# Late ternary sets: sums of absolute values on VectorE in place of ScalarE

### What does this kernel compute?

```python
def _weight_quant(w):
    s = 1.0 / jnp.clip(jnp.mean(jnp.abs(w)), 1e-05)
    return jnp.clip(jnp.round(w * s), -1.0, 1.0) / s

def _bitlinear(x, w, nw):
    xn = _rmsnorm(x, nw, BIT_EPS)
    return _act_quant(xn) @ _weight_quant(w)

def _mlp(x, wg, wd, ng, nd):
    y = _bitlinear(x, wg, ng)
    g, u = jnp.split(y, 2, axis=-1)
    return _bitlinear(jax.nn.silu(g) * u, wd, nd)
```

### Which lines change?

The sums of sets 5 to 8 are issued by VectorE, as reductions with absolute value, after `gain_hidden` (and, in one round, the probabilities) and ahead of the round's chunks; ScalarE's call at the end of the round is gone. The reduction has no scale, so the unit takes the factor 1/count, which makes it two operations of one column for a late set in place of one of two columns; the counts that others wait for follow.

```diff
+    def dve_sums(self, dve, m):
+        s = self.SLOT[m]
+        dve.wait_ge(self.loaded[s], 32 * (1 + sum(1 for a in self.SLOT[:m] if a == s)))
+        for n, (raw, w, count) in enumerate(self.parts(m)):
+            dve.tensor_reduce(self.sums[:, m, n:n + 1], raw.rearrange("p k n -> p (k n)"), AX.X, ALU.add,
+                              apply_absolute_value=True).then_inc(self.summed, 1)
...
+    def units_to(self, m):
+        return m + max(0, m - self.FRONT)
+
     def dve_round(self, dve, m, total):
         unit = self.p.units[:, m, :]
         dve.wait_ge(self.total, m + 1)
-        dve.tensor_scalar(unit, total, 1e-5, None, ALU.max).then_inc(self.united, 1)
-        dve.wait_ge(self.united, m + 1)
+        if m < self.FRONT:
+            dve.tensor_scalar(unit, total, 1e-5, None, ALU.max).then_inc(self.united, 1)
+        else:
+            for n, (raw, w, count) in enumerate(self.parts(m)):
+                dve.tensor_scalar(unit[:, n:n + 1], total[:, n:n + 1], 1.0 / count, 1e-5, ALU.mult, ALU.max).then_inc(
+                    self.united, 1)
+        dve.wait_ge(self.united, self.units_to(m + 1))
         dve.reciprocal(self.scale[:, m, :], unit).then_inc(self.scaled, 1)
...
                     if r == -2:
                         probabilities()
+                    if late(r + 6):
+                        sets.dve_sums(dve, r + 6)
                     for n in range(quota.get(r, 2)):
                         if chunks:
                             chunks.pop(0)()
...
                     if live(r):
                         take_rows(r)
-                    if late(r + 6):
-                        sets.act_sums(act, r + 6)
...
                         if j == 1:
-                            pe.wait_ge(sets.united, min(e + 6, sets.N))
+                            pe.wait_ge(sets.united, sets.units_to(min(e + 6, sets.N)))
```

### What does the profiler show before the change?

One profiled execution on the slowest core, in us unless ns is written; L12 is line 12 of the kernel. 1 busy time (PEld: TensorE's weight loads), 2 busy tenths in 40 slices (PEclk: granted clock), 3 DMA queues, 4 the chain that ended last, 5 costly groups with the idle time before them and its releaser, 6 DMA issues.

```text
span 1210.5 us, 13483 instructions
## 1 busy us (share of the span) xinstructions
PE 952.3 (79%) x4572; PEld 491.3 (41%) x4572; DVE 810.7 (67%) x1491; ACT 579.5 (48%) x962; POOL 310.9 (26%) x288
## 2 busy tenths in 40 slices
PE   6931555513324899989989998998999899999997
PEld 6931332201212444434444443444444345444443
DVE  5698876737898678597667858766785864843111
ACT  0056798544444654545465454546445434542220
POOL 2005654102302133123213312321331232121120
PEclk9999777756656999999999999999999999999999
DMA  9982653261201001200020020002001001000000
GB/s 332 386 187 89 234 171 108 79 226 37 85 18 35 18 18 43 99 9 7 28 79 1 11 86 10 1 27 79 1 18 44 9 1 53 18 1 27 9 1 35
DMA packets 50388, 82.28 MB, mean 68 GB/s; under 512 B 13909, under 2 KB 15061, under 8 KB 50320
## 3 DMA queue, kind: packets, MB, share of 16 engines
q1 hardware_dynamic: 42512, 68.78, 17.0%
q0 software_dynamic: 7808, 12.64, 3.6%
HBM read 77.15 MB, written 14.71 MB: 76 GB/s over the span
## 4 chain that ended last, share of the span: by engine, by line
PE 28%; DVE 23%; ACT 15%; issue 11%; POOL 1%; DMA 1%; DVEq 0%; ACTq 0%; POOLq 0%; SPq 0%
PE psum L1572 5%; PE psum L1571 5%; PE psum L1570 5%; DVE hidden L1175 4%; PE psum L1554 3%; PE psum L1557 3%; PE psum L1555 3%; PE psum L1590 2%; ACT L1399 2%; DVE sum_v L1134 2%; ACT silu L1399 2%; ACT inverse L1382 2%; DVE shared_u L1192 2%; ACT L1382 1%; DVE shared_factors L1199 1%
## 5 line engine op out<-in xcount | busy, mean ns | idle before, releaser
L1554 PE MATMUL psum<-xh,w_gu_h 128*128 128x512 f16 x704 | 270.6, 384 | 47.1 <-DVE hidden L1175 37.9
L1555 PE MATMUL psum<-xlo,w_gu_h 128*128 128x512 f16 x704 | 270.8, 385 | 0.0
L1074 POOL TENSOR_TENSOR hidden_l<-hidden,hidden_h 128x512 f16<-128x512 f32 x88 | 114.6, 1302 | 393.6 <-ACT hidden_h L1403 393.6
L1557 PE MATMUL psum<-xh,w_gu_l 128*128 128x512 f16 x704 | 185.2, 386 | 0.0
L1175 DVE SCALAR_TENSOR_TENSOR hidden<-psum,kd,silu 128x512 f32<-128x512 f32 x88 | 65.5, 744 | 156.8 <-ACT silu L1399 156.8
L1403 ACT ACTIVATE hidden_h<-hidden 128x512 f16<-128x512 f32 x88 | 55.5, 630 | 198.6 <-DVE hidden L1175 198.6
L1570 PE MATMUL psum<-w_d,hidden_h 128*128 128x512 f16 x352 | 133.4, 379 | 0.0
L1571 PE MATMUL psum<-w_d,hidden_h 128*128 128x512 bf16 x352 | 133.4, 379 | 0.0
L1572 PE MATMUL psum<-w_d,hidden_l 128*128 128x512 f16 x352 | 133.4, 379 | 0.0
L1554 PEld LDWEIGHTS psum<-xh,w_gu_h 128*128 128x128 f16 x704 | 69.5, 99 | 138.8 <-DVE hidden L1175 49.8
L1557 PEld LDWEIGHTS psum<-xh,w_gu_l 128*128 128x128 bf16 x704 | 70.1, 100 | 86.9 <-issue 6.6
(11 more groups left out here) (297 smaller groups left out, 1651.4 us busy)
## 6 DMA issues: line engine op xcount, KB each, us to landing
arena<-in_x SPq DMA_DIRECT2D x8, 1024.0 KB, 14.6
arena<-in_xT SPq DMA_DIRECT2D x8, 1024.0 KB, 14.5
x_ring<-in_x SPq DMA_DIRECT2D x8, 1024.0 KB, 5.6
vT<-in_ctx SPq DMA_DIRECT2D x32, 256.0 KB, 2.7
out<-hidden SPq DMA_DIRECT2D x32, 256.0 KB, 2.0
slot_rows<-arena SPq DMA_DIRECT2D x8, 768.0 KB, 3.7
w_d<-in_Wd SPq DMA_DIRECT2D x6, 512.0 KB, 13.4
w_d<-in_Wg SPq DMA_DIRECT2D x2, 1024.0 KB, 11.1
```

The lines of the kernel that those rows point to most:

```text
L1074: pool.tensor_tensor(hl[:, j, :], h[:, j % 2, :], hh[:, j, :], ALU.subtract).then_inc(hl_ready, 1)
L1554: pe.matmul(bank(2 * b + n), p.w_gu_h[:, k, a], xh[:, k, :], start=(k == 0), stop=False)
L1555: pe.matmul(bank(2 * b + n), p.w_gu_h[:, k, a], xlo[:, k, :], start=False, stop=False)
L1557: mm = pe.matmul(bank(2 * b + n), p.w_gu_l[:, k, a], xh[:, k, :], start=False, stop=(k == KH - 1))
```

### How long did it take before?

| what | value |
|---|---|
| time, median of 3 | 1214.29 us (1213.68 to 1214.71) |
| the profiled execution's own time | 1212.25 us |
| its span | 1210.5 us |
| busy, of the span | PE 952.3, DVE 810.7, ACT 579.5, POOL 310.9 us |
| busy, 135.00 to 178.18 us (43.18 us) | DVE 34.57, ACT 39.28, POOL 24.78, PE 25.95 us |
| busy, 182.88 to 251.54 us (68.66 us) | DVE 42.55, ACT 46.55, POOL 17.50, PE 35.79 us |

### What happened to the run time?

New time over old: 1.0037, so close to no change.

The changed kernel takes 1218.23 us (median of 5 runs, 1215.63 to 1221.91) against 1213.75 us (1211.45 to 1214.71) for the kernel before, here over five runs: a ratio of 1.0037, 95% interval 1.0021 to 1.0052, so 4.5 us slower. The profiled execution took 1217.59 us with a span of 1215.8 us, 5.3 us more than before.

The account below looks back on a forecast made before the run. Expert rounds were taken as bound by a chain through VectorE, ScalarE, TensorE and GpSimd; 13.6 + 0.3 - 7.4 - 3.9 = 2.6 us later, nothing after giving back the rest, led to 1216.8 us, range 1214.0 to 1219.0.

Parts of the forecast that it names:

- The first round pays its 3.4 us in full, since VectorE has no wait there.: First of the four expert rounds: VectorE had no wait to fill, so a pair of reductions costs its whole 3.4 us.
- A pair of reductions takes 3.4 us, four 13.6 us.: VectorE between rounds: 2.28 and 1.22 us for 2048 and 1024 values, 3.4 us a pair overlapped, 13.6 us for four.
- The small unit operation, split in two, adds 0.3 us over three rounds.: VectorE's unit of a late set: splitting its small operation adds about 0.3 us over three rounds.
- VectorE fills its 7.4 us of waits.: Between the rounds: VectorE's waits for ScalarE and GpSimd, 7.4 us, would be nearly all filled and come off.
- ScalarE starts the fourth rounding 3.9 us after its factors are ready, because of its sums, and these 3.9 us go too.: Last of the four rounds: factors ready near 178.95 us, used by ScalarE only at 182.88 us; these 3.9 us come off.
- The later rounds give some back.: Rounds after the first of the four: they regain part of the loss; no separate size given.
- the sum 13.6 + 0.3 - 7.4 - 3.9 = 2.6 us: End of the fourth round: reductions plus split unit, less VectorE's waits and ScalarE's late start, make it 2.6 us later.

### Why was the prediction right, and which of its terms were not?

It forecast 1216.8 us, within 1214.0 to 1219.0, with slower as the likelier side; 1218.23 us was measured, 4.5 us slower where 2.5 were forecast. The direction and the first term, what the reductions cost the first round, were right for the reason given; the terms behind it, by which the later reductions cost much and win much back, were not, and that they nearly cancelled was luck.

The main cause is the reduction of set 5, the first of the four, on VectorE. It stands ahead of the factors of expert 0 and delays them by 3.24 us (138.24 against 135.00 us), and, since VectorE has no wait in the whole stretch, the unit of set 5, the clipped mean made from its sums, by as much (145.08 against 141.84 us). TensorE waits for that unit with expert 0's down matmuls (those with its second matrix), before and after, and starts them 3.30 us later (145.35 against 142.05 us). The long idle times ahead of that, 6.15 us on ScalarE and 5.15 us on TensorE in place of 0.87, are seen first but end before that wait does. With set 5 alone moved to VectorE the kernel was 0.34% slower (0.24 to 0.45%), the whole loss of the change (0.37%); with sets 6 to 8 moved and set 5 left on ScalarE it was 0.04% slower (-0.08 to 0.16%).

- *The first round pays its 3.4 us in full, since VectorE has no wait there.* Right: 3.24 us at the factors and 3.30 us at TensorE's down matmuls. At the gate and up of expert 2 (the matmuls with its first matrix) the two profiles are 3.86 us apart; the further 0.6 us are the twelve transposes of expert 2's rows, which took 2.77 us at a granted clock of 0.50 against 2.16 us at 0.68 before. With sets 7 and 8 alone moved, a kernel that is the one before up to there, they took 2.77 us as well, so no run shows that the reduction lengthens them.
- *A pair of reductions takes 3.4 us, four 13.6 us.* Right: 3.41 us each. The Trainium skill, "VectorE: DVE Perf Modes" (The perf-mode tier table), has this operation at its basic rate (1x) for bfloat16 and float32 alike. The traces agree for float32, the only type run here: 2.29 us for 2048 values and 1.21 for 1024 are 1.05 ns for each value more.
- *The small unit operation, split in two, adds 0.3 us over three rounds.* No row stood behind it. From the unit to the operation behind it VectorE took 0.18 us before (141.84 to 142.02 us) and 0.25 us after (145.08 to 145.33 us), so 0.07 us a round, some 0.2 us in three.
- *VectorE fills its 7.4 us of waits.* Right as a reading of VectorE (1.6 us of waits are left), but no gain of the kernel: they were waits behind a longer chain.
- *ScalarE starts the fourth rounding 3.9 us after its factors are ready, because of its sums, and these 3.9 us go too.* This step failed. The sums did lie there, but TensorE was at work on gate and up beside them, from 180.23 to 185.5 us, and wanted the rounding that began at 182.88 us only for the transposes behind, which started at 185.31 us without a wait. With the sums on both engines the kernel was 0.29% slower (0.17 to 0.40%), much as with the change; with the sums left out on both engines, but for one value, it was no faster (0.07% slower, -0.03 to 0.16%). So the 11.7 us that ScalarE was spared (four pairs of sums of 2.93 us) were worth nothing that can be measured; about as much, 11.6 us, came back as waits for VectorE's factors.
- *The later rounds give some back.* Wrong for the same reason: with sets 7 and 8 alone moved the time was the same (0.02%, -0.08 to 0.12%). The three rounds from expert 2's gate and up to expert 5's are these matmuls, 4.0 to 5.3 us, and some 11 us more (11.05, 11.05, 11.39 before; 11.80, 11.15, 11.05 after). Only the first of these after is longer, by 0.75 us, where VectorE was late with the unit of set 6 and TensorE waited 2.21 us for it in place of 0.49; with set 5 alone moved that round took 11.07 us.

So the sum 13.6 + 0.3 - 7.4 - 3.9 = 2.6 us came near by terms that cancel: the runs show 3.2 to 3.3 us for one reduction and nothing else that they can tell apart. The median moved by 4.5 us, with an interval of 0.21 to 0.52% (2.5 to 6.3 us) that has 3.3 us in it; what the last 1.2 us are is not shown. In the two profiles the difference is 3.3 us when the last gate and up start (229.27 against 225.96 us) and 4.6 us at the next stage, mostly since these matmuls took 5.28 us against 4.25 (granted clock 0.50 over 229.20 to 234.60 us after, 0.63 over 225.90 to 230.30 us before). That they took 5.28 us in the profile without the sums as well, a kernel as fast as before within its interval, suggests that about 1 us of a profile hangs on TensorE's granted clock and not on the sums. Whether the change itself shifts that clock for the worse in the late rounds stays open.

### What carries over to other kernels?

Before a wait is counted as a gain, look at what the other engines do in that time: an engine that starts late costs nothing while its product is not yet wanted, and here the next user, TensorE, was busy until later. The longest idle time need not be on the path: TensorE stood idle for 5.15 us, and then waited once more, for the engine that was late itself. A move of work between engines is priced place by place, not by its sum: of the four places here one had no other engine's work to lie beside, and it made all of the loss that the runs can tell apart. A kernel with the moved work on both engines, and one with it on neither, separate what is paid from what is relieved in two runs.

### What did the runs show of the hardware?

GpSimd's power (one operation on three values per partition, ahead of each expert's factors) took 2.24 and 2.25 us before, where VectorE had started an operation with two inputs beside it (lines 173 and 184), and 0.91 and 0.89 us at the same two places after, where a reduction stood there. Where VectorE only waited, as ahead of experts 2 and 3 before, it took 0.88 and 0.89 us. The timeline of GpSimd before, ahead of experts 0 and 1:

```profile
131.83 2.24 POOL L448 TENSOR_TENSOR ex_factors<-ex_factors,ex_half 128x3 f32<-128x3 f32 x1 [3.56 <-DVE ex_factors L678]
...
146.19 2.25 POOL L448 TENSOR_TENSOR ex_factors<-ex_factors,ex_half 128x3 f32<-128x3 f32 x1 [2.56 <-DVE ex_factors L678]
```

And after, beside the first two of the four reductions:

```profile
131.75 0.91 POOL L463 TENSOR_TENSOR ex_factors<-ex_factors,ex_half 128x3 f32<-128x3 f32 x1 [3.48 <-DVE ex_factors L693]
...
149.49 0.89 POOL L463 TENSOR_TENSOR ex_factors<-ex_factors,ex_half 128x3 f32<-128x3 f32 x1 [7.36 <-DVE ex_factors L693]
```

So a reduction beside GpSimd's work did not slow it. The Trainium skill, "SBUF — State Buffer" (Who interferes with whom), says that on trn2 such a reduction never contends with GpSimd, while an operation with two inputs in SBUF does with its reads; the traces agree with both halves. It brought nothing here, because the factors waited for VectorE itself.
